# WKV mixing of 512 tokens placed beside the next feed-forward chunk

**Profiler page.** The page is one execution under the profiler, slowest core; times in us unless marked ns, Lnnn a source line. Parts: engine busy times, 40 slices in busy tenths (PEclk is TensorE's granted clock), DMA queues, the critical chain, the costliest instruction groups (busy, mean ns, idle before and its releaser), DMA issues.

```text
span 827.2 us, 11386 instructions
## 1 busy us (share of the span) xinstructions
PE 735.0 (89%) x3447; PEld 462.3 (56%) x3447; DVE 568.7 (69%) x1523; ACT 518.2 (63%) x908; POOL 522.3 (63%) x457
## 2 busy tenths in 40 slices
PE   3899999744699999999987699999999999999897
PEld 2677777533477777766655354444434434337665
DVE  5556466889873563766676876877678688575763
ACT  2887887521487888866665056565665455666665
POOL 4688898611397886876675044664766466657666
PEclk9899999975799999999998589999999999999999
DMA  9100011000000000000003640043024002000000
GB/s 233 47 0 1 0 66 62 1 0 0 1 1 1 0 1 0 1 2 0 1 0 69 140 99 2 0 91 64 2 52 102 2 11 119 2 2 1 13 13 26
DMA packets 20090, 25.36 MB, mean 31 GB/s; under 512 B 5788, under 2 KB 14408, under 8 KB 19784
## 3 DMA queue, kind: packets, MB, share of 16 engines
q1 hardware_dynamic: 18744, 24.60, 11.8%
q10 hardware_dynamic: 1264, 0.14, 0.1%
q0 software_dynamic: 32, 0.00, 0.0%
HBM read 8.35 MB, written 3.67 MB: 15 GB/s over the span
## 4 chain that ended last, share of the span: by engine, by line
PE 63%; DVE 23%; ACT 6%; issue 3%; POOL 2%; DMA 2%; SPq 1%; ACTq 0%; DVEq 0%; POOLq 0%
PE ps L1110 8%; PE ps L1122 7%; PE ps L1073 6%; PE ps L764 6%; PE ps L765 5%; PE ps L766 5%; PE ps L859 5%; PE ps L856 5%; PE ps L857 5%; PE ps L1132 3%; DVE hb L1742 3%; DVE mc L1922 3%; PE ps L848 2%; DVE mc L1917 2%; DVE v_sb L1833 2%
## 5 line engine op out<-in xcount | busy, mean ns | idle before, releaser
L680 POOL TENSOR_TENSOR qst<-hb,qst 128x512 fp32r<-128x512 f32 x144 | 187.2, 1305 | 70.2 <-ACT qst L1283 67.5
L1451 ACT ACTIVATE hb<-ps 128x512 f32<-128x512 f32 x256 | 142.4, 599 | 90.8 <-PE ps L1110 75.7
L1742 DVE TENSOR_TENSOR hb<-hb,ps 128x512 f32<-128x512 f32 x192 | 130.2, 685 | 78.1 <-PE ps L848 40.1
L1283 ACT ACTIVATE qst<-hb 128x512 fp32r<-128x512 f32 x240 | 150.9, 629 | 52.0 <-DVE hb L1742 51.0
L1922 DVE TENSOR_REDUCE mc<-ps 128x1 f32<-128x512 f32 x224 | 139.9, 677 | 41.3 <-PE ps L1073 41.2
L680 POOL TENSOR_TENSOR kst<-hb,qst 128x512 fp32r<-128x512 f32 x96 | 124.4, 1306 | 36.0 <-ACT qst L1283 35.4
L746 POOL TENSOR_TENSOR acc<-hb 128x512 f32<-128x512 f32 x63 | 80.1, 1290 | 94.4 <-ACT hb L1451 94.4
L1274 ACT ACTIVATE hb<-ps,b1T 128x512 f32<-128x512 f32 x160 | 109.7, 686 | 23.6 <-PE ps L766 22.8
L1110 PE MATMUL ps<-qst,kst 98*128 98x512 f32 x256 | 109.7, 443 | 4.9 <-DMA qst<-mt 3.5
L1110 PEld LDWEIGHTS ps<-qst,kst 98*128 98x128 f32 x256 | 47.6, 190 | 87.2 <-ACT hb L1451 56.2
L857 PE MATMUL ps<-qst,kst 128*128 128x512 f32 x240 | 94.6, 394 | 0.0
(11 more groups left out here) (292 smaller groups left out, 1390.6 us busy)
## 6 DMA issues: line engine op xcount, KB each, us to landing
qst<-qk SPq DMA_DIRECT2D x48, 128.0 KB, 2.4
kst<-qk SPq DMA_DIRECT2D x48, 128.0 KB, 2.4
ffn_split<-qst SPq DMA_DIRECT2D x1, 1920.0 KB, 6.0
qst<-ffn_split SPq DMA_DIRECT2D x1, 1920.0 KB, 7.3
x<-in_L_attn_x_dram SPq DMA_DIRECT2D x2, 512.0 KB, 6.3
hb<-in_L_ffn_w_dram SPq DMA_DIRECT2D x1, 1024.0 KB, 8.6
out_dram<-x SPq DMA_DIRECT2D x4, 256.0 KB, 2.3
ffn_split<-kst SPq DMA_DIRECT2D x1, 640.0 KB, 9.2
```

What stands on the lines that cost most here:

```text
L680: nc.gpsimd.tensor_tensor(hidden_lo[u % SLOTS], hslot(S, u, True), hidden_hi[u % SLOTS].bitcast(F32), ALU.subtract).then_inc(hid_lo, 1)
L1283: A(hidden_hi[u % SLOTS], hslot(S, u, True), ACT.Copy).then_inc(hid_hi, 1)
L1451: A(probs_of(G * UN + n)[:, j, :], ps[:, at % SC_BANKS, :], ACT.Exp, scale=HD ** -0.5).then_inc(A1.ex, 1)
L1742: V.tensor_tensor(hslot(S, u, True), hslot(S, u, False), ps[:, G_BANKS[f.gate(u) % 2], :], ALU.mult).then_inc(S.gated, 1)
```

**Timings so far.**

| what | value |
|---|---|
| median of three runs | 829.04 us |
| the profiled execution | 829.22 us |
| its span | 827.2 us |
| PE busy | 735.0 us (89%) |
| VectorE (DVE) busy | 568.7 us (69%) |
| ScalarE (ACT) busy | 518.2 us (63%) |
| GpSimd (POOL) busy | 522.3 us (63%) |
| mean granted TensorE clock | 0.95 |
| add of F0A's four chunks to x (L1748) starts | 64.42, 97.13, 128.64, 167.04 us |
| add of the mixing's four chunks (L1843) starts | 188.54, 205.12, 217.99, 226.09 us |
| add of F0B's four chunks (L1748) starts | 258.70, 291.37, 324.99, 357.22 us |

**Reference program.**

```python
x = L0_attn_x                                        # (2, 1024, 128)
x = x + 0.5 * _L0_ffn_ref(_layernorm(x), ...)        # F0A: 8 experts, top 2, and 2 shared ones, gelu
x = x + _L0_attn_ref(_layernorm(x), ...)             # A0: the WKV mixing
x = x + 0.5 * _L0_ffn_ref(_layernorm(x), ...)        # F0B: the same weights as F0A
x = x + 0.5 * _L1_ffn_ref(...)                       # F1A
x = x + _L1_attn_ref(...)                            # A1
x = x + 0.5 * _L1_ffn_ref(...)                       # F1B

def _L0_attn_ref(x, time_decay, time_first, time_mix, Wk, Wv, Wr, Wo):
    xs = jnp.pad(x, ((0, 0), (1, 0), (0, 0)))[:, :-1]          # the token before
    xm = x * time_mix + xs * (1.0 - time_mix)
    k = jnp.einsum('btc,dc->bdt', xm, Wk)
    v = jnp.einsum('btc,dc->bdt', xm, Wv)
    r = jnp.einsum('btc,dc->btd', xm, Wr)
    k = jnp.exp(jnp.minimum(k, 60.0))
    kv = k * v
    ...
    wkv = _depthwise_causal_conv(kv, w, T, C)                  # decaying sums over all earlier tokens
    wk = _depthwise_causal_conv(k, w, T, C) + 1e-09
    rwkv = jax.nn.sigmoid(r) * jnp.swapaxes(wkv / wk, 1, 2)
    return jnp.einsum('btc,dc->btd', rwkv, Wo)
```

**Patch.** Mixing chunk n no longer has a stage of its own. Layer 0 becomes one list of eight feed-forward chunks (F0A 0 to 3, F0B 0 to 3, then F1A), and position p of this list carries, at fixed units, all steps of mixing chunk p-1 but the last two: the output product and the add stand at units 4 and 5 of position p+1. The keys use one PSUM bank (T_BANK), the values and then the receptance the other (R_BANK). The reciprocal is cut into four parts of 128 columns, one per unit. The loops over chunks in F0A and F0B are written out. The split of the weights of F1 moves from F0A's third chunk to its first. F0B's first routing, which stood between the stages, is now that of any chunk. In the diff P, CH, TT and NCH are 128, 512, 4 and 4.

```diff
@@ -163,6 +163,7 @@
                 self.xt = sem(name + "_xt")
                 self.xm = sem(name + "_xm")
                 self.kvr = sem(name + "_kvr")
+                self.kv = sem(name + "_kv")
                 self.ke = sem(name + "_ke")
                 self.sg = sem(name + "_sg")
...
@@ -385,6 +386,8 @@
             k = u % SLOTS + (SLOTS if gated else 0)
             return hb[:, k * CH:(k + 1) * CH]
 
+        F0_ORDER = (*((F0A, n) for n in range(NCH)), *((F0B, n) for n in range(NCH)), (F1A, 0), (F1A, 1))
+
         block = ctx.enter_context(nc.Block())
 
 
@@ -397,17 +400,27 @@
         GATES1 = dict(lt=4, sg=4, rank=5, order=6, pair=7, comb=8, parts=8, ct=11, ce=11)
         READ1 = dict(stats=4, rs=4, norm=9, tr=11, xh=11, xl=11, router=13, lg=13)
 
-        MIX_BESIDE = {4: ("stats0",), 5: ("stats1",), 6: ("norm0",), 7: ("norm1",), 10: ("tr0", "xt0"), 11: ("mix0",),
-                      13: ("tr1", "xt1"), 14: ("mix1",), 15: ("stats2",), 17: ("norm2",), 19: ("tr2", "xt2"), 20: ("mix2",)}
-        MIX_BESIDE_POOL = {4: ("rs0",), 5: ("rs1",), 15: ("rs2",)}
+        MIX_BESIDE = {4: ("out",), 5: ("add", "stats"), 6: ("rs",), 7: ("norm",), 8: ("tr", "xt"), 9: ("mix",), 10: ("k", "exp"),
+                      11: ("cap", "kread"), 13: ("v", "kv"), 14: ("r", "tanh", "ksum"), 15: ("sigmoid", "kvsum"),
+                      16: ("rread", "den"), 17: ("num", "eps"), 18: ("gate", "invert0"), 19: ("invert1",),
+                      20: ("invert2",), 21: ("invert3",), 22: ("divide",)}
+        MIX_LATER = 1
+        F1_SPLIT = {12: ("f1up",), 14: ("f1down", "f1uplow"), 16: ("f1downlow",)}
 
         def mix_parts(n):
 
             return (v_sb[:, ((n % 2) * 3 + k) * CH:((n % 2) * 3 + k + 1) * CH] for k in range(3))
 
-        KVR = ((0, 1, 2), (3, 4, 5))
-        MIX_IN = (R_BANK, R_BANK, R_BANK, T_BANK)
-        MIX_OUT = (R_BANK, R_BANK, 4, T_BANK)
+        def run_beside(u, p, steps):
+
+            if p == 0:
+                for name in F1_SPLIT.get(u, ()):
+                    if name in steps:
+                        steps[name]()
+            for name in MIX_BESIDE.get(u, ()):
+                n = p - 2 if name in ("out", "add") else p - 1
+                if name in steps and 0 <= n < NCH:
+                    steps[name](n)
 
         def run_named(names, steps, S):
...
@@ -705,14 +718,6 @@
             pow_route(F0A, 0)
             second_biases()
 
-            def beside_mix(u):
-                if u == 0:
-                    first_states()
-                run_named(MIX_BESIDE_POOL.get(u, ()), {"rs": lambda S, n: pow_ln(S, n, n % 2)}, A0)
-
-            ffn(F0A, beside=beside_mix)
-            pow_ln(A0, 3, 1)
-
             def gate_average(n):
 
                 _, num, sg = mix_parts(n)
@@ -720,14 +725,11 @@
                 pool.wait_ge(A0.sg, 2 * n + 2)
                 nc.gpsimd.tensor_tensor(num, num, sg, ALU.mult).then_inc(A0.gt, 1)
 
-            gate_average(0)
-            gate_average(1)
-            pow_ln(F0B, 0, 0)
-            gate_average(2)
-            pow_ln(F0B, 1, 1)
-            gate_average(3)
-            pow_route(F0B, 0)
-            ffn(F0B, then=F1A)
+            STEPS_MIX = {"rs": lambda n: pow_ln(A0, n, 1), "gate": gate_average}
+            for p in range(2 * NCH):
+                if p == 1:
+                    first_states()
+                main(*F0_ORDER[p], F0_ORDER[p + 1], F0_ORDER[p + 2], lambda u: run_beside(u, p, STEPS_MIX))
             ffn(F1A, beside=lambda u: run_named(READ_BESIDE_POOL.get(u, ()), {"rs": lambda S, n: pow_ln(S, n, n)}, A1))
             ones_rows()
             pool.wait_ge(set_p, KST_ONES)
...
@@ -936,60 +938,46 @@
                 main(S, NCH - 1, (then, 0) if then else None, (then, 1) if then else None, beside)
 
 
-            def mix_in(S, n):
-                if n in (1, 2):
-                    pe.wait_ge(A0.xm, n)
-                tr_in(A0, n, n % 2, MIX_IN[n])
-
-            def mix_products(n):
+            def mix_in(n):
+                tr_in(A0, n, 1, T_BANK)
+
+            def mix_product(n, w, bank):
+                c = slice(w * P, (w + 1) * P)
+                split3(ps[:, bank, :], a0w[:, 0, c], a0w[:, 1, c], xh[:, chunk(n)], xl[:, chunk(n)]).then_inc(A0.kvr, 1)
+
+            def mix_keys(n):
                 pe.wait_ge(A0.xm, n + 1)
-                if n >= 2:
-                    pe.wait_ge(A0.nd, n - 1)
-                    pe.wait_ge(A0.sg, 2 * n - 3)
-                for w in range(3):
-                    c = slice(w * P, (w + 1) * P)
-                    last = split3(ps[:, KVR[n % 2][w], :], a0w[:, 0, c], a0w[:, 1, c], xh[:, chunk(n)], xl[:, chunk(n)])
-                last.then_inc(A0.kvr, 1)
+                mix_product(n, 0, T_BANK)
+
+            def mix_values(n):
+
+                S, m = F0_ORDER[n + 3]
+                pe.wait_ge(S.xn, m + 1)
+                mix_product(n, 1, R_BANK)
+
+            def mix_receptance(n):
+                pe.wait_ge(A0.kv, n + 1)
+                mix_product(n, 2, R_BANK)
 
             def mix_out(n):
+
+                S, m = F0_ORDER[n + 1]
                 _, num, _ = mix_parts(n)
                 pe.wait_ge(A0.rw, n + 1)
-                if n == 0:
-                    pe.wait_ge(A0.xm, 3)
-                elif n == 1:
-                    pe.wait_ge(A0.xu, 1)
-                elif n == 2:
-                    pe.wait_ge(A0.nd, 4)
-                else:
-                    pe.wait_ge(F0B.ce, 1)
+                pe.wait_ge(S.xu, m + 1)
                 for t in range(TT):
-                    last = mm(ps[:, MIX_OUT[n], t * P:(t + 1) * P], num[:, t * P:(t + 1) * P], a0o[:, :], start=True, stop=True)
+                    last = mm(ps[:, T_BANK, t * P:(t + 1) * P], num[:, t * P:(t + 1) * P], a0o[:, :], start=True, stop=True)
                 last.then_inc(A0.yd, 1)
 
+            STEPS_MIX = {"tr": mix_in, "k": mix_keys, "kread": lambda n: pe.wait_ge(A0.ke, n + 1), "v": mix_values,
+                         "r": mix_receptance, "rread": lambda n: pe.wait_ge(A0.sg, 2 * n + 1), "out": mix_out}
+
             start(F0A)
-            ffn(F0A, beside=lambda u: run_named(MIX_BESIDE.get(u, ()), {"tr": mix_in}, A0))
-            mix_products(0)
-            mix_products(1)
-            mix_in(A0, 3)
-            mix_products(2)
-            mix_out(0)
-            mix_products(3)
-
-            tr_in(F0B, 0, 0)
-            mix_out(1)
-            pe.wait_ge(A0.xu, 2)
-            router(F0B, 0)
-            logits_back(F0B, 0)
-            tr_in(F0B, 1, 1)
-            mix_out(2)
-            router(F0B, 1)
-            logits_back(F0B, 1)
-            gates_in(F0B, 0)
-            pe.wait_ge(set_lo, F1_LO)
-            pe.wait_ge(consts1, CONSTS1)
-            first_units(F0B)
-            mix_out(3)
-            pe.wait_ge(A0.xu, 3)
+            for p in range(2 * NCH):
+                if p == NCH + 1:
+                    pe.wait_ge(set_lo, F1_LO)
+                    pe.wait_ge(consts1, CONSTS1)
+                main(*F0_ORDER[p], F0_ORDER[p + 1], F0_ORDER[p + 2], lambda u: run_beside(u, p, STEPS_MIX))
 
 
...
@@ -1370,38 +1356,29 @@
                 if n >= 2:
                     act.wait_ge(A0.xm, n)
                 at = (n % 2) * CH + 1
-                A(seq[:, at:at + CH], ps[:, MIX_IN[n], :], ACT.Copy, scale=cols[:, 6:7]).then_inc(A0.xt, 1)
+                A(seq[:, at:at + CH], ps[:, T_BANK, :], ACT.Copy, scale=cols[:, 6:7]).then_inc(A0.xt, 1)
 
             def mix_exp(n):
-                act.wait_ge(A0.kvr, n + 1)
+                act.wait_ge(A0.kvr, 3 * n + 1)
                 if n >= 2:
                     act.wait_ge(A0.rw, n - 1)
                 ek, _, _ = mix_parts(n)
-                A(ek, ps[:, KVR[n % 2][0], :], ACT.Exp).then_inc(A0.ke, 1)
-
-            def mix_gate(n):
-                act.wait_ge(A0.kvr, n + 1)
+                A(ek, ps[:, T_BANK, :], ACT.Exp).then_inc(A0.ke, 1)
+
+            def mix_tanh(n):
+                act.wait_ge(A0.kvr, 3 * n + 3)
                 _, _, sg = mix_parts(n)
-                A(sg, ps[:, KVR[n % 2][2], :], ACT.Tanh, scale=0.5).then_inc(A0.sg, 1)
+                A(sg, ps[:, R_BANK, :], ACT.Tanh, scale=0.5).then_inc(A0.sg, 1)
+
+            def mix_sigmoid(n):
                 act.wait_ge(A0.sg, 2 * n + 1)
+                _, _, sg = mix_parts(n)
                 A(sg, sg, ACT.Identity, bias=half[:, 0:1], scale=0.5).then_inc(A0.sg, 1)
 
-            ffn(F0A, beside=lambda u: run_named(MIX_BESIDE.get(u, ()), {"xt": mix_before}, A0), before_last=split_f1)
-            mix_exp(0)
-            mix_exp(1)
-            mix_gate(0)
-            mix_gate(1)
-            mix_before(A0, 3)
-            mix_exp(2)
-            mix_exp(3)
-            split_hi(F0B, 0)
-            mix_gate(2)
-            mix_gate(3)
-            logits(F0B, 0)
-            split_hi(F0B, 1)
-            logits(F0B, 1)
-            gates(F0B, 0)
-            first_units(F0B)
```

(142 more changed lines are left out.)

**Predicted.** TensorE bounds layer 0's chunks, VectorE the mixing stage. Four mixed chunks 158 us, the next 33.5, two plain 65, weight splits 1: 257.5 in place of 292.8, so 35 less, 794 us, range 781 to 807.

**After the run.** The edit cost 0.73% of the run time.

The kernel with the change takes 836.06 us (median of 6 runs, 833.96 to 838.11) beside 829.36 us of the kernel before in the same comparison: 1.0073 times as long, with a 95% interval of 1.005 to 1.0097. It is 6 to 7 us slower, where 35 us less were forecast.

What follows compares the result with a forecast made beforehand.

Steps and rivals of the forecast that it cites:

- the seam: Mixing stage between layer 0's fourth and fifth chunk, 59.1 us, bound by VectorE; claimed to go, leaving seven of eight stretches.
- the three chunks behind the mixed ones: After the four mixed chunks: one with only the last output and add, 33.5 us, and two plain ones, 65 us.
- the weight splits: Splits moving into layer 0's first chunk, claimed to cost 1 us more there.
- The work that each engine gains: Per mixed chunk: TensorE gains 4 us to 36.6, VectorE about 16 to 34, ScalarE 2.5 plus table loads to 34.
- up to four: Table loads of 1.28 us each that ScalarE gains per mixed chunk, as Exp and Tanh stand between Gelus.
- The waits of TensorE: In each mixed chunk, short in-order chains between nearly full engines make TensorE wait an estimated 3 us, giving 39.5 us.
- The two chains in which I had looked for waits: In mixed chunks, mix to keys to Exp and values to product to receptance, where TensorE waits 3 us per chunk.
- the table loads and the in-order waits: Rival: they hold every mixed chunk 13 us more, over 52 us, ending near 845 us; chance of slower 0.02.

**Why the prediction was wrong.**

The forecast was 794 us (781 to 807), 35 us less; measured were 836.06 us, 6 to 7 us more than the kernel before.

- **That the seam goes: right.** The stage of 59.1 us between the two feed-forward stages is gone, and the three chunks behind the mixed ones take 33.4, 33.7 and 32.3 us, 99.4 together, where I had 98.5. The first chunk ends at 64.25 us as before (64.42), with the weight splits in it; I had 1 us for them.
- **The work that each engine gains: nearly right.** TensorE's busy time in a mixed chunk at full clock was 36.4 us (worked out for the third one) and 37.3 us in the best order tried, where the clock stayed full; I had 36.6. VectorE's was 35.3 where I had 34: it gained 17.6 us and not 16. ScalarE's was 31.2 and not 34, as a mixed chunk loads two tables (one ahead of Exp, one ahead of the next Gelu) and not up to four; Tanh ran behind Gelu with none. The Trainium skill, ScalarE: Activation LUTs (Table sets: the hidden batching unit), says that tables are loaded as sets of functions and lists Tanh in more than one of them. That Tanh needs no load behind Exp the trace of before shows, and that it needs none behind Gelu the trace of after; one load takes 1.28 us in both.
- **The waits of TensorE, "I estimate, 3 us per chunk": wrong, and this is nearly the whole miss.** A mixed chunk takes 49.4 us on average, not 39.5; 4 x 9.9 is 40 us, against a miss in the total of 42. In the third mixed chunk TensorE waits 9.3 us at four places and runs for 11.8 us at a granted clock of 0.57 to 0.64, the lower of its two levels (1.2 GHz) for most of it, after two of these waits; that costs about 4.8 us more (an estimate from these two stretches), and I had put it at nothing. The two chains in which I had looked for waits (mix to keys to Exp, values to product to receptance) held the smaller ones; the longest wait is for the mixing's layernorm, whose 1/sigma comes from GpSimd, an engine that the sum left out. I had read the room from busy times, and those were right: with 41.2 us at most of 50.6 no engine is full.

The main cause of the outcome: the mixing is one chain through all four engines, each with a fixed order, and TensorE now stands in the middle of it. In a plain chunk the last step of a unit, GpSimd's rounding rest, ends about 2.6 to 5.3 us behind the unit's up product (in the chunk from 258.7 us of the kernel before, at 1.6 us a unit), so the other engines run up to three units behind, and this costs nothing, as TensorE takes their results four units later. The steps of mixing ask for an answer after one or two units, and the answer stands behind the other engines' own unit work. The longest case is the layernorm at unit 7: its 1/sigma stood on GpSimd behind a rounding rest of 1.3 us and the routing's power of 1.0 us, and TensorE waited 5.3 us for it. Placing this one step of 1.0 us one unit earlier, with no work changed, took the kernel from 836.1 to 817.9 us, so to below the kernel before: the part of a mixed chunk up to the values' product went from 28.95 to 24.46 us, and with it the half clock behind the wait. VectorE, ScalarE and GpSimd were busy in that part for the same 19.1, 16.8 and 16.9 us, so it is the order and not the amount of work that set it; taking 3.2 us of VectorE's work out of the part behind it left it at 28.95 us. This one move gives back 18 of the 42 us of the miss, and the best order tried 21; the other half is read from the waits that remain, and no run removed them.

Sized by runs, on average per mixed chunk and not to be added up, since they overlap: that one step 4.3 to 4.5 us; the table loads in the middle of the chain 2 us (828.1 us in all with Exp and Tanh replaced by functions that load no table); the half clock 1.2 us, and 2.5 us in the third chunk (831.2 us in all with TensorE kept busy in its waits); 3.2 us less of VectorE's work in the later part 1.6 to 1.8 us (828.8 us in all), of which about 1.3 us in the third chunk are the work and the rest the clock.

The rival that I gave, "the table loads and the in-order waits", with a size of 13 us more per chunk, had the right mechanism in its second half: it was 9.9, and the loads were 2 of them. I had nothing against it but that no row showed it, and the last chunk before the seam, with mixing steps for three quarters of the tokens, took 38.4 us with TensorE busy for 31.2. Of the 7.2 us without TensorE, 6.1 were waits of the mixing's transposes, in plain sight in the trace of the kernel before:

```profile
147.30 0.66 PE L788 MATMUL ps<-ident,xn 128*128 128x128 f32 x4 [2.59 <-DVE xl L1507]
160.50 1.09 PE L788 MATMUL ps<-ident,xn 128*128 128x128 f32 x4 [3.53 <-DVE xn L1573]
```

I priced four chunks with far more of these steps at less than half of that.

Left open: the best order tried (the 1/sigma of both layernorms one unit earlier, the keys one unit later) still took 814.8 us, its mixed chunk 44.0 us with 6.6 us of waits left at six places. Whether an order exists in which they go was not found out. The wait of the values' product at unit 13 was attacked in two ways: freed of the layernorm, the product no longer waited and the receptance's waited 2.3 us in its place, as VectorE has the same layernorm ahead of the product of keys and values; with the layernorm's 1/sigma one unit earlier, 1.4 to 2.0 us of the wait were left.

**What to carry to other kernels.**

When a serial stage is spread over a loop that is full, the room is not in the busy times alone: follow each hop of the chain (producer's place in its engine's order, what stands ahead of it, the lag of that engine behind the one that will wait) and price the waits from a row where such steps already stand. A short step whose result TensorE waits for is worth trying ahead of the unit's own work on its engine: here one such move gave 18 us, a second one of the same kind nothing. A wait that is cut at one consumer can turn up at the next, as long as the producer's order stays.

**What the runs showed of the hardware.**

Some of VectorE's instructions of the mixing got longer once GpSimd was working beside them. One group of the kernel after, over the whole span (line, shapes and count, then busy us and mean ns of one):

```profile
L1818 DVE TENSOR_SCALAR v_sb<-v_sb 128x512 f32<-128x512 f32 x4 | 6.0, 1508 | 0.0
```

In the stage of their own, where GpSimd was busy for 11.1 of 59.1 us, the same add of 1e-9 took 420 ns, so it takes 3.6 times as long. The multiplication by the reciprocal (L1830) grew from 688 to 1154 ns. The cap of the keys, an instruction of the same form, grew from 418 to 1539 ns, and the instructions that add a token's own term (L1814) from 752 to 1053 ns. The scans did not grow evenly: six of the eight took 1.27 to 1.29 us, where the mean before was 1.29, and the two that began in the first half of a rounding rest took 2.03. The product of keys and values, which reads PSUM, took 689 ns, and 688 before.

What the long ones have in common is where they begin. The cap in the third mixed chunk, and GpSimd's rounding rest beside it:

```profile
187.44 1.30 POOL L693 TENSOR_TENSOR qst<-hb,qst 128x512 fp32r<-128x512 f32 x1 [3.73 <-ACT qst L1270]
...
187.48 1.54 DVE L1796 TENSOR_SCALAR v_sb<-v_sb 128x512 f32<-128x512 f32 x1
```

All four caps and all four adds of 1e-9 began within such a rest of 1.3 us and ended 0.27 to 0.29 us after it, as if they had been held until it was over. The kernel before has the pair already, in one form of the layernorm, first beside rounding rests and then with GpSimd idle:

```profile
157.31 3.04 DVE L1573 TENSOR_SCALAR xn<-x,mv,rstd 128x128 f32<-128x128 f32 x4
...
195.81 1.11 DVE L1573 TENSOR_SCALAR xn<-x,mv,rstd 128x128 f32<-128x128 f32 x4
```

The same form took 3.1 us a chunk in the run that freed the values' product of the layernorm, where it always stood beside rounding rests; the form that reads its 1/sigma from PSUM took 1.1 there.

The Trainium skill, GPSIMD Engine Reference (section Specifications), says that the two engines share SBUF interfaces, with contention for VectorE's instructions in a two-port mode or with two SBUF inputs. The trace agrees for those with two SBUF inputs (L1814, L1830, two of the scans) and for the product that reads PSUM, which did not grow; for the cap, the add and the layernorm, with one SBUF tensor each, the trace shows the growth but not their mode.

Per mixed chunk the means of the scans, of L1814, of the add of 1e-9 and of L1830 come to 2 x 0.18 + 2 x 0.30 + 1.09 + 0.47 = 2.5 us more of VectorE, and the cap to 1.1. I had priced VectorE's share from rows in which GpSimd was mostly idle.
